# Attention phase of a fused state-space, retention and mixture-of-experts kernel: turned block rows in another PSUM buffer, retention gates one step ahead

### Which function is being tuned?

```python
x   = layernorm(h)
sig = sigmoid(x @ W_ret + b_ret)
ret_t = 0.5 * sig_t + 0.5 * ret_{t-1}               # a scan over the tokens
h1  = layernorm(x + ret, ln1_scale, ln1_bias)
out = layernorm(h1 + gelu(h1 @ W1 + b1) @ W2 + b2, ln2_scale, ln2_bias)
h   = h + out
# then: h = h + moe(layernorm(h)), two of eight experts for each token, and a shared one
```

### Which lines change?

The turned feed-forward rows go into psG in place of psY, turned z always into psX, and the logits into free columns of psX. The retention product of block i+1 goes into psY in step i, between the halves of W2's product, its tanh follows the copies of h1 on ScalarE, and its scan ends the step on VectorE. Block 0's are made ahead of the steps. In the steps, the scanned retention is turned after two W1 products; the normalised rows of block i-2 are awaited ahead of the W2 product.

```diff
--- before.py
+++ after.py
-W1_BEFORE_RET, W1_BEFORE_R, W2_BEFORE_H1 = 1, 4, 4
-GELU_BEFORE_TANH, GELU_BEFORE_N2, GELU_BEFORE_X, GELU_BEFORE_COPIES = 1, 2, 3, 5
-SPLITS_AFTER_SCAN, SPLITS_IN_LN = 2, 3
+W1_BEFORE_R, W2_BEFORE_H1 = 2, 4
+GELU_BEFORE_N2, GELU_BEFORE_X, GELU_BEFORE_COPIES = 2, 3, 5
+SPLITS_BEFORE_ROWS, SPLITS_IN_LN = 0, 3
...
-        tokY = [rowsY[:, D * t:D * (t + 1)] for t in range(TB)]
+        rowsG = psG[:].rearrange("p a b -> p (a b)")
+        tokG = [rowsG[:, D * t:D * (t + 1)] for t in range(TB)]
...
-        LG = psG[:, 0, 0:TB * NE].rearrange("p (t e) -> p t e", e=NE)
+        LG = psX[:, 0, SEQ:SEQ + TB * NE].rearrange("p (t e) -> p t e", e=NE)
...
+            def scan(b):
+                for k in range(DC):
+                    dve.wait_ge(tanh_done, b * DC + (k + 1))
+                    if b:
+                        dve.wait_ge(r_turned, b)
+                    V.tensor_tensor_scan(ret[:, k, :], halves[:], th[:, k, :], -2.0, ALU.mult, ALU.add).then_inc(scanned, 1)
...
-                        tiles += tokY
+                        tiles += tokG
...
-                             3 if mid and not front else 0, splits)
-                if front:
-                    for k in range(DC):
-                        dve.wait_ge(tanh_done, f * DC + (k + 1))
-                        V.tensor_tensor_scan(ret[:, k, :], halves[:], th[:, k, :], -2.0, ALU.mult, ALU.add).then_inc(scanned, 1)
+                             2 if mid else 0, splits)
...
-                splits(SPLITS_AFTER_SCAN if front else FB)
+                splits(SPLITS_BEFORE_ROWS if front else FB)
...
                 if mid:
                     residual(m, 1 - q, 1)
+                if more:
+                    scan(f + 1)
...
             x_low(0)
+            scan(0)
             iterations(dve, step)
...
+            def tanh_of(b):
+                act.wait_ge(ret_mm, b + 1)
+                if b:
+                    act.wait_ge(scanned, b * DC)
+                for k in range(DC):
+                    A.activation(th[:, k, :], Y[:, k, :], ACT.Tanh, bias=cols[:, 4, k:k + 1], scale=0.5).then_inc(tanh_done, 1)
...
-                if mid:
-                    for k in range(GELU_BEFORE_TANH if front else 0):
-                        gelu_of(m, k, first)
-                if front:
-                    act.wait_ge(ret_mm, f + 1)
-                    for k in range(DC):
-                        A.activation(th[:, k, :], X[:, k, :], ACT.Tanh, bias=cols[:, 4, k:k + 1], scale=0.5)\
-                            .then_inc(tanh_done, 1)
...
                 if mid:
-                    for k in range(GELU_BEFORE_TANH if front else 0, GELU_BEFORE_N2 if front else FB):
+                    for k in range(GELU_BEFORE_N2):
                         gelu_of(m, k, first)
...
-                        a = normalise(n2[:, j, :], tokY[j], 1, j)
+                        a = normalise(n2[:, j, :], tokG[j], 1, j)
...
                     h1_of(q, 0)
                     h1_of(q, 1)
+                if more:
+                    tanh_of(f + 1)
                 if tail:
                     act.wait_ge(z_turned, t + 1)
-                    A.activation(zT[:, :, bass.ds(t * SEQ, SEQ)], Y if front else X, ACT.Copy).then_inc(z_copied, 1)
+                    A.activation(zT[:, :, bass.ds(t * SEQ, SEQ)], X, ACT.Copy).then_inc(z_copied, 1)
...
             act.wait_ge(b_ret_halved, 1)
+            tanh_of(0)
             iterations(act, step)
...
+            def retention(b):
+                pe.wait_ge(x_split, b + 1)
+                if b:
+                    pe.wait_ge(r_ready, b)
+                for n in range(DC):
+                    for k in range(DC):
+                        mm = product(psY[:, n, 0:SEQ], ret_w, (slice(None), k, slice(n * P, (n + 1) * P)),
+                                     x_hi[:, k, :], x_lo[:, k, :], k == 0, k == DC - 1)
+                mm.then_inc(ret_mm, 1)
...
-                    for k in range(W1_BEFORE_RET):
-                        hidden(m, k, first)
-                if front:
-                    pe.wait_ge(x_split, f + 1)
-                    if mid:
-                        pe.wait_ge(h1_copied, f * (2 * DC))
-                    for n in range(DC):
-                        for k in range(DC):
-                            mm = product(psX[:, n, 0:SEQ], ret_w, (slice(None), k, slice(n * P, (n + 1) * P)),
-                                         x_hi[:, k, :], x_lo[:, k, :], k == 0, k == DC - 1)
-                    mm.then_inc(ret_mm, 1)
-                if mid:
-                    for k in range(W1_BEFORE_RET, W1_BEFORE_R):
+                    for k in range(W1_BEFORE_R):
                         hidden(m, k, first)
                 if front:
                     pe.wait_ge(scanned, (f + 1) * DC)
-                    if tail:
-                        pe.wait_ge(n2_ready, t + 1)
                     to_tokens(ret).then_inc(r_turned, 1)
...
                     hidden(m, 5, first)
+                    if tail:
+                        pe.wait_ge(n2_ready, t + 1)
                     down(m, 0, range(0, 3))
                     hidden(m, 6, first)
                     down(m, 0, range(3, 5))
                     hidden(m, 7, first)
                     down(m, 0, range(5, 8))
...
+                if more:
+                    retention(f + 1)
+                if mid:
                     down(m, 1, range(0, W2_BEFORE_H1))
                 if front:
                     pe.wait_ge(h1n_ready, f + 1)
                     if more:
                         pe.wait_ge(x_split, f + 2)
+                    else:
+                        pe.wait_ge(z_copied, t)
+                        pe.wait_ge(lg_kept, t - 1)
                     to_features(h1n, psX).then_inc(h1_turned, 1)
                 if mid:
                     down(m, 1, range(W2_BEFORE_H1, FB))
-                def ffn_rows():
...
-                    to_tokens(r2T).then_inc(r2_turned, 1)
...
-                    to_features(zn, psY if front else psX).then_inc(z_turned, 1)
+                if tail or last:
+                    if front:
+                        pe.wait_ge(h1_copied, (f + 1) * (2 * DC))
...
                 if last:
                     pe.wait_ge(z_copied, t)
...
+                if tail:
+                    pe.wait_ge(z_ready, t + 1)
+                    to_features(zn, psX).then_inc(z_turned, 1)
+                if mid:
+                    pe.wait_ge(r2_ready, (m + 1) * DC)
+                    for j in range(TB):
+                        for k in range(DC):
+                            mm = T.transpose(tokG[j][:, k * P:(k + 1) * P], r2T[:, k, j * P:(j + 1) * P], ident[:])
+                    mm.then_inc(r2_turned, 1)
...
             pe.wait_ge(w_low, 1)
+            retention(0)
             iterations(pe, step)
```

More of the change, by code:

```diff
@@ L841, in step @@
                     A.activation(sh_w[0][:], raw[:, 0:W_SH], ACT.Copy).then_inc(sh_high, 1)
-                if mid and front:
+                if mid:
                     for k in range(GELU_BEFORE_N2, GELU_BEFORE_X):
@@ L938, in step @@
                 f, m, t = i, i - 1, i - 2
-                first = at(i, 1)
+                first = i == 1
                 if mid:
-                    if at(i, 1):
+                    if i == 1:
                         pe.wait_ge(w_low, 2)
                     pe.wait_ge(h1_split, (m + 1) * DC)
-                    for k in range(W1_BEFORE_RET):
-                        hidden(m, k, first)
-                if front:
-                    pe.wait_ge(x_split, f + 1)
-                    if mid:
-                        pe.wait_ge(h1_copied, f * (2 * DC))
-                    for n in range(DC):
-                        for k in range(DC):
-                            mm = product(psX[:, n, 0:SEQ], ret_w, (slice(None), k, slice(n * P, (n + 1) * P)),
-                                         x_hi[:, k, :], x_lo[:, k, :], k == 0, k == DC - 1)
-                    mm.then_inc(ret_mm, 1)
-                if mid:
-                    for k in range(W1_BEFORE_RET, W1_BEFORE_R):
+                    for k in range(W1_BEFORE_R):
                         hidden(m, k, first)
@@ L967, in step @@
                     pe.wait_ge(x_ready, f + 2)
-                    if front:
-                        pe.wait_ge(tanh_done, (f + 1) * DC)
+                    if t >= 1:
+                        pe.wait_ge(z_copied, t)
+                    if t >= 2:
+                        pe.wait_ge(lg_kept, t - 1)
+                    if f >= 1:
+                        pe.wait_ge(h1_copied, f * (2 * DC))
                     to_features(xn[1 - q], psX).then_inc(x_turned, 1)
                 if mid:
+                    hidden(m, 5, first)
+                    if i == 1:
+                        pe.wait_ge(w_low, 3)
                     if tail:
[L974 to L979, removed]
+                        pe.wait_ge(n2_ready, t + 1)
                     down(m, 0, range(0, 3))
@@ L984, in step @@
```

(22 more changed lines are left out.)

### What does the profiler show before the change?

How to read it: one execution, slowest core, us unless ns; L and a number is a source line. 1 busy time by engine, 2 the same in 40 slices (tenths; PEclk the granted TensorE clock), 3 DMA queues, 4 the chain that set the end, 5 groups by cost and what they waited for, 6 DMA issues and landing times. The chain is left out here.

```text
span 694.9 us, 10344 instructions
## 1 busy us (share of the span) xinstructions
PE 495.8 (71%) x3828; PEld 464.2 (67%) x3828; DVE 484.8 (70%) x1259; ACT 283.2 (41%) x506; POOL 182.0 (26%) x211
## 2 busy tenths in 40 slices
PE   0004053138888989899895357949999999997895
PEld 0004043137878888888785356949999999997895
DVE  7999987286696696786678567516655555557776
ACT  1040221256477677768667143103444444331110
POOL 5769800100000000000000767700000000027773
PEclk9999999977999999999997567979999999999898
DMA  7900202472510120110000232272466665234443
GB/s 268 400 0 2 46 3 55 107 117 75 120 24 1 24 23 1 24 21 3 1 1 0 76 129 92 98 172 58 102 154 150 151 155 138 58 85 131 144 130 114
DMA packets 43013, 60.00 MB, mean 86 GB/s; under 512 B 11864, under 2 KB 37209, under 8 KB 42584
## 3 DMA queue, kind: packets, MB, share of 16 engines
q1 hardware_dynamic: 34728, 43.72, 22.3%
q0 software_dynamic: 7808, 15.67, 9.5%
q10 hardware_dynamic: 432, 0.02, 0.0%
HBM read 32.19 MB, written 27.26 MB: 86 GB/s over the span
## 5 line engine op out<-in xcount | busy, mean ns | idle before, releaser
L392 PE MATMUL psK<-pw_re,l_re 64*32 64x64 f32 x512 | 25.2, 311 | 95.1 <-DVEq L344 95.1
L392 PEld LDWEIGHTS psK<-pw_re,l_re 64*32 64x32 f32 x512 | 22.5, 149 | 95.6 <-DVEq L344 95.6
L1423 ACT ACTIVATE silu_g<-psGU 128x384 f32<-128x384 f32 (+1 forms) x64 | 33.9, 531 | 118.1 <-PE psGU L1493 118.1
L1138 POOL DMA_INDIRECT expert_rows<-ring,slot_in x48 | 52.2, 1088 | 93.2 <-DVEq L708 75.9
L1286 POOL DMA_INDIRECT ring<-expert_out,slot_out x24 | 25.1, 1047 | 173.4 <-DMA expert_out<-y_out 166.4
L1306 DVE TENSOR_TENSOR act_a<-silu_g,psGU 128x384 f32<-128x384 f32 (+1 forms) x64 | 38.5, 601 | 38.0 <-ACT silu_g L1423 37.8
L1491 PE MATMUL psGU<-job_x_hi,sh_w 128*128 128x384 f32 x128 | 47.8, 374 | 20.7 <-DVE act_a L1306 12.8
L612 POOL DMA_DIRECT2D H<-in_ln_bias x8 | 10.4, 1302 | 169.4 <-ACT xn L779 169.4
L797 ACT ACTIVATE g<-psF,b 128x384 f32<-128x384 f32 x64 | 37.6, 588 | 37.9 <-PE psF L916 37.8
L914 PE MATMUL psG<-sh_w,w 128*128 128x384 f32 x128 | 45.1, 352 | 10.8 <-DVE sh_w L632 10.7
L914 PE MATMUL psF<-h_hi,w 128*128 128x384 f32 x128 | 46.5, 364 | 4.8 <-DVE h_lo L663 3.1
(11 more groups left out here) (240 smaller groups left out, 1622.7 us busy)
## 6 DMA issues: line engine op xcount, KB each, us to landing
expert_rows<-H SPq DMA_DIRECT2D x10, 768.0 KB, 18.6
xin<-expert_rows SPq DMA_DIRECT2D x8, 960.0 KB, 11.4
expert_out<-y_out SPq DMA_DIRECT2D x16, 480.0 KB, 4.0
raw<-in_ex_w SPq DMA_DIRECT2D x8, 768.0 KB, 7.5
H<-in_ln_bias POOLq DMA_DIRECT2D x8, 384.0 KB, 7.5
out<-H SPq DMA_DIRECT2D x8, 384.0 KB, 2.8
raw<-in_raw_w SPq DMA_DIRECT2D x1, 2304.0 KB, 11.4
ssm_kernel<-k_out SPq DMA_DIRECT2D x16, 128.0 KB, 2.1
```

Source lines behind the costliest of these rows:

```text
L392: pe.matmul(out, l_re[r, h].rearrange("p c a -> p (c a)"), pw_re[r, h, 0:NB], start=True, stop=False)
L1138: G.indirect_dma_start(out=xs[:, :], out_offset=bass.IndirectOffsetOnAxis(ap=slot_in[:, k, b * TB + t:b * TB + t + 1], axis=0), in_=z_stag ...
L1423: A.activation(silu_g[par][:, 0:w], psGU[:, 2 * par, 0:w], ACT.Silu).then_inc(silu_ready, 1)
```

### What were the times without the change?

| | us |
|---|---|
| median of three runs | 695.76 (695.24 to 695.91) |
| the profiled execution | 696.65 |
| its span | 694.9 |
| TensorE matmul busy | 495.8 (71%) |
| VectorE busy | 484.8 (70%) |
| ScalarE busy | 283.2 (41%) |
| GpSimd busy | 182.0 (26%) |

### Did it help?

Run time went up by 7.3%.

The changed kernel takes 746.85 us (median of four, 745.58 to 748.58), the kernel before 695.84 us on the same chip: 51.0 us more, a ratio of 1.073 (95% interval 1.070 to 1.076). The prediction was 712 us, 701 to 720. The direction was right; the loss is three times the forecast.

The account below looks back on a forecast made before the run. No engine was taken as full where the change acts; a chain of waits through statistics, normalised rows and third gelu to the fifth W1 product bounds it. 10 + 6 + 2 - 2 = 16 us over 695.8: 712 us, range 701 to 720.

Parts of the forecast that it names:

- The third gelu's time does not depend on the retention product: Feed-forward chain to the fifth W1 product: the third gelu ends at 250.0 us regardless of the 2.1 us retention product ahead.
- About 2 us more in each of five steps, 10 us: Steps still making the next block's gates: the moved product waits for x_lo behind the last gelu and split; 10 us more.
- Most of the 1.5 us wait for VectorE's last low part goes, as the scan leaves the path to it: TensorE's wait for VectorE's split at 261.18: most of 1.5 us goes, as VectorE loses the 1.8 us scan before it.
- At the start 6 us, for statistics that now follow the scan and a product ahead of a turn: Start: block 1's statistics behind the scan, 4 us; its product ahead of block 0's turn, 2 to 4 us; together 6 us.
- At the end 2 us, for the third gelu of block 7 held behind the normalised rows: End of the steps: ScalarE holds block 7's third gelu behind the normalised rows, 2 us more.
- Some 2 us given back by earlier block rows and fewer waits for PSUM: Across the kernel: earlier block rows and fewer waits for shared PSUM give back some 2 us.
- The way to the other side, 688 us: Moved product fills last gelu and split waits, 1.5 us in each of six steps; start won back: 688 us; faster 0.10.

### Why the direction was right and the size three times too small

**The main cause of the 51 us.** The change makes each block's retention product one step ahead. Before, that product filled time in which TensorE waited anyway for the third gelu; now that time is empty, the product stands on the path, and the chain to that gelu is longer by two operations put into the statistics. With only the PSUM buffers and the order of gelus in the last steps changed, and the retention and the low parts left where they were, the kernel took 709.4 us, 12.1 above the kernel before on that chip; the whole change is 51.0 above. So 39 us come from making the retention ahead, with the orders changed along with it. In one full step, 33.9 us in place of 27.2, the traces and runs put this down as follows:

- The product on the path: 2.1 us at full clock. With ten of its twelve matmuls left out, the kernel before did not get faster (ratio 0.9995), while the changed one took 13.5 us less. The prediction had this term, and it was right in kind and size.
- The low clock, 2.5 us. TensorE stands idle 4.2 us ahead of the fifth W1 product, and its next matmuls start 0.32 us apart at a granted clock of 0.56 to 0.59, which is the 1.2 GHz level for most of the stretch; a second such stretch (0.50) falls on the retention product. With 24 useless matmuls put into the idle time the clock stayed at 1.00 in this step, its period fell from 33.9 to 31.4 us, and the kernel took 8.4 us less. The Trainium skill, in TensorE: Matmul & The Clock Gate, section "HAM oscillation — how this bites in real kernels", describes kernels whose idle gap in each iteration brings the low clock back each time, and counts its cost apart from the wait's; the filled gap agrees with that, with 33.9 and 31.4 us.
- Two of the gelus' low parts inside the statistics, 1.2 us: 6.4 us in place of 5.2 to the end of the statistics, and all of it on the chain statistics, normalised rows, third gelu, fifth W1 product. With both taken out of there the gap was 3.0 us, and the kernel took 14.1 us less, by more than the chain alone explains; that the clock gave the rest is likely, not shown.
- The shared psX, 0.6 us: z's turn and the logits wait for the copies of h1. With the retention and the low parts left where they were, the period was 27.8 us.
- What is left, some 0.3 us, I did not follow.

The prediction step by step:

**The third gelu's time does not depend on the retention product.** True for the product, and I stopped there. The same diff puts two low parts into the statistics ahead of that gelu (`3 if mid and not front else 0` becomes `2 if mid else 0`), and the prediction does not mention them. The fifth W1 product, which waits for that gelu, starts 9.3 us behind the first in place of 8.1.

**About 2 us more in each of five steps, 10 us.** This is the step that failed. The seven periods between the norms of block 0 and block 7 grew by 37.7 us; in the six behind the first, each grew by 4.3 to 6.9 us, 35.7 together. The mis-sized term is the cost of a step: it held the product where it went, and put at nothing the time that the product left. That time is now a gap of 4.2 us: 2.1 us that the product filled, 1.2 us of longer chain, and 0.9 us of waits and pauses that were there before, 0.45 of it for the scan. Of the gap itself only the 1.2 us delay the step; the clock behind it costs 2.5 us more, and 0.6 us comes from psX. The count of steps was short by one too: block 7's product moves like those of blocks 2 to 6.

**Most of the 1.5 us wait for VectorE's last low part goes, as the scan leaves the path to it.** It stays: 1.51 to 1.53 us in all full steps. The scan was not on that path. VectorE makes the statistics of the block's first norm between the low parts of the seventh and the eighth gelu, 2.96 us before and 2.97 after, and it starts them when the seventh gelu is in; for that gelu it already waited 0.21 us in the kernel before, and now it waits 1.92 us. Taking 1.8 us of scan off VectorE's program only made its own wait longer.

**At the start 6 us, for statistics that now follow the scan and a product ahead of a turn.** 5.0 us at the first norm and 2.0 us in the first period: 7 us. The statistics start behind the scan now, at 147.74 us in place of 140.16, and the next product stands ahead of block 0's turn (160.27 to 163.77 us). Mechanism and size were about right.

**At the end 2 us, for the third gelu of block 7 held behind the normalised rows.** 7.0 us from block 7's norm to the rows for the experts. TensorE waits 5.9 us there for that gelu; with six gelus ahead of the rows this stretch was 5.0 us shorter and the kernel 4.9 us faster. The mechanism was right, the size was not.

**Some 2 us given back by earlier block rows and fewer waits for PSUM.** Nothing of this is seen in the steps; the shared psX costs 0.6 us in each.

**The way to the other side, 688 us,** asked for the product to fill waits at its new place. The 1.5 us wait stands just ahead of the product, in front of a piece of W2 that comes first, and stays; between that piece and the product there is only a 0.4 us wait for its own x_lo. The 4 us wait is elsewhere, in front of a product that waits for a gelu.

Open: the 1.4 us between the rows for the experts and the first expert product, the 2.3 us that the experts' phase gives back, and why some steps lose more to the clock than others. A filled gap together with low parts behind the statistics was not tried, so the terms are not shown to add up in one kernel.

### What carries over to other kernels?

Work that stands in time in which its engine would wait costs nothing there. Before such work is moved, ask what fills its old place. If nothing does, the old place gets no shorter, the work is added in full at the new one, and on TensorE the lower clock behind the hole can come on top (2.1 and 2.5 us of a step here). Then read every number that the diff changes in an order of operations: two operations of 0.56 us put inside one chain of waits lengthened it by 1.2 us, while the 1.8 us scan taken out of the way of another low part left that wait at 1.5 us.

### What did the runs show of the hardware?

Work of no use made a kernel faster: with 24 matmuls put into the idle time of each step it was 42.6 us above the kernel before, without them 51.0. In the changed kernel a wait of 4.2 us was followed by 3 us at a granted clock of 0.56 to 0.59. A wait of only 1.5 us, at 284.17 us, was followed by 0.50 from 286 us; in the kernel with the gap filled, where no 4 us wait went before it, a 1.5 us wait at 311.25 us was followed by 0.50 from 314 us. The same 1.5 us wait in the kernel before was followed by no lower clock: the granted clock there is 1.00 from 164 to 372 us. In the changed kernel too, the same wait at 218.83, 318.05 and 351.39 us left the clock at 1.00. So the length of the last wait alone does not tell whether the clock falls. The Trainium skill, in TensorE: Matmul & The Clock Gate, section "What's actually happening", has two levels only, set by how busy TensorE has been of late; the spacings of 0.175 and 0.32 us are the two that these traces show.
